# Every engine's steps laid out anew in one common order, with identity matmuls at other steps

## The chip, the cores and the metric

The kernel runs as one program on all 8 cores of one Trainium2 chip. The metric is the time of one execution on the device, in microseconds, of the slowest core. Each core has five engines that run side by side and meet through semaphores: PE (TensorE, matmul), DVE (VectorE), ACT (ScalarE), POOL (GpSimd) and SP (SyncE, which here issues the DMAs).

## What is computed

A residual stream x of 2 x 512 tokens x 128 features goes through four layers, each with a cross attention to 77 context tokens and a feed-forward part. Cut to its last lines, the reference is:

```python
x = x + L0_xattn(layernorm(x), ctx, mask)      # 16 heads of 8, softmax, then fc_w
x = x + L0_ffn(layernorm(x), W1, W2)           # ternary weights: clip(round(W / mean|W|))
x = x + L1_xattn(layernorm(x), ctx, ...)       # 16 heads of 64, projections from and to 128
x = x + L1_ffn(layernorm(x), gate, up, down)   # inputs, hidden and weights rounded to nvfp4 in blocks of 16
x = x + L2_xattn(layernorm(x), ctx, mask, ...) # 16 heads of 8 with projections
x = x + L2_ffn(layernorm(x), ...)              # four transformer layers, below
x = x + L3_xattn(layernorm(x), ctx, mask)      # one head of 128
x = x + L3_ffn(layernorm(x), ...)              # sparse mixer: 2 of 8 experts, 512 wide
```

L2_ffn is the bulk: four times RMS norm, attention over the 512 tokens (16 query heads of 64, 4 key/value heads, RoPE, causal softmax), then RMS norm and a mixture of 8 experts of 256, of which each token takes 2. All is in float32. Where more than one pass of TensorE is needed for its precision, an operand is split into a high and a low part and multiplied in three passes (high x high, high x low, low x high).

## The kernel before

Cores 0 to 3 take batch element 0 and cores 4 to 7 element 1. Up to the last of the four transformer layers each core does all 512 tokens (four tiles of 128, in two halves h = 0 and 1). In the last of them it does queries for its own 128 tokens only, and the output stage (L3_xattn and L3_ffn) is for those tokens alone.

The stages are numbered s: 0 is L0's cross attention, 1 the ternary feed-forward, 2 L1's "full" attention, 3 the nvfp4 feed-forward, 4 L2's cross attention; then come the four transformer layers. `transformer_steps()` (L119) lists all work up to the output stage as **steps**, each a part and a key: `("context_rows", 4, 3)` is the scores of tile 3 in stage 4. `PLACES` (L410) gives each of some 2150 steps its place in one common order, `in_places()` (L609) sorts them into `STEPS`, and each engine walks `STEPS` in its own loop (L1194 POOL, L1732 PE, L1995 ACT, L2568 DVE) and issues what it has to do for that step. So `PLACES` says in which order each engine meets its work. A step waits only for what it needs, by a semaphore whose value is its count in that order (`number`, L665), and an engine can't pass a step that still waits.

Two things hang on the order. PSUM banks are taken in turns in the order of the steps (`SPARE_USERS` banks 4 and 7, `WIDE_USERS` banks 3 and 5, L651), each user waiting until the reader of the second-last one is done. And `FILL` (L635) names steps ahead of which PE runs identity matmuls of 128x512 in bf16 into a bank that is about to be overwritten (`fill`, L1271, `keep_busy`, L1266, recorded as L1269); their result is never read. The order of the DMAs on SP's queue is written out apart from `STEPS` (L1054 onwards).

The steps that the change and the prediction speak of:

- `context_rows(s, t)`: scores of a tile against the 77 context tokens on PE (L1332, and L1333 for the mask); `context_max(s, t)`: their maxima on DVE (L2173, L2174); `maxima(s, h)`: their turning on PE (L1341); `context_scores`, `context_values` on PE (L1352 to L1355, L1367), `context_probs` on ACT.
- `masks(s)` on DVE (L2144, L2145 for s = 0; L2149, L2150 for s = 4); the latter wait for the loads of stage 4. `weights4_high` and `weights4_low`: splitting stage 4's weights (ACT L2046).
- `place`: the context's values spread over the heads (DVE L2160). `spread` is its PE part (L1313).
- `absolute_max3`, `matrix_max3`, `scales3` on DVE (L2266, L2271, L2277 to L2294): block scales of the nvfp4 weights. `scale_weights3`, `round_weights3` on POOL (L1173, L1178 to L1180) and `binades3` on DVE (L2301, L2302) round them.
- `ln_stats`, `ln_norm` (DVE L2112, L2122), `ln_rsqrt` (POOL L1157, L1158), `ln_features` (PE L1299): layer norm.
- `probs2`, `values2_out` (ACT L2027, L1896), `scores2`, `stage_out` (PE L1452; L1384, L1405 for s = 2): full attention. `gate3(t)` (PE L1493), `turn3` (PE L1502), `quantise_hidden3` (DVE L2240 to L2261), `add`: nvfp4 feed-forward.
- `features`, `project`, `rotate`, `rope`, `high`, `low`, `rows` (PE L1568), `max` (DVE L2497), `shift` (POOL L1240), `block` (PE L1598 to L1605), `probs` (ACT L1974), `values` (PE L1630): attention of the transformer layers. `project` is PE L1290 to L1292.
- The output stage after the last step, on PE: the experts of the last transformer layer (L1711, L1723), `turn_x3` (L1826, L1829), `turn_probs3` (L1832, L1834), `turn_xn3` (L1837, L1839), then the experts of L3_ffn (again L1723 and L1711).

The heart of `fill` and the walk of the steps:

```python
def fill(part, key, taken):
    n = FILL.get((part,) + key, 0)
    if n and taken < len(SPARE_USERS):
        wait_read(SPARE_USERS, *SPARE_USERS[taken])
        keep_busy(n, bank[spare_bank(SPARE_USERS[taken][0], *SPARE_USERS[taken][1])])
    return taken + ((part, key) in SPARE_TURNS)
```

Of the kernel before, what the change touches and what calls it, by code (L numbers as in the profile page):

```python
# [118 lines left out]
def transformer_steps():  # L119
# [292 lines left out]
    "context_high": (0, 147),
    "ln_stats": (2, 7, 73, 107, 114, 156, 239, 286, 298, 349, 368, 460),
    "ln_rsqrt": (3, 10, 77, 109, 119, 157, 242, 289, 301, 352, 369, 463),
    "keys_high": (5, 205),
    "ln_norm": (4, 12, 85, 110, 123, 159, 247, 292, 303, 354, 371, 509),
    "x_high": (8, 19, 91, 117, 130, 163, 306, 357),
    "ln_features": (6, 16, 88, 115, 128, 162, 304, 356),
    "context_low": (13, 230),
    "x_low": (9, 21, 93, 120, 131, 169, 308, 358),  # L420
    "constants": (51,),
    "keys_low": (15, 232),
    "context_rows": (11, 22, 31, 39, 315, 321, 367, 372),
    "spread": (18, 25, 27, 195, 224, 226),
# [1 line left out]
    "maxima_out": (32, 55, 326, 382),
    "place": (23, 29, 33, 198, 227, 233),
    "maxima": (30, 53, 325, 381),
    "context_scores": (34, 36, 42, 44, 47, 60, 62, 71, 74, 79, 328, 329, 332, 333, 343, 386, 391, 394, 404, 410),
    "absolute_sums": (14,),  # L430
    "context_probs": (37, 40, 45, 48, 50, 64, 69, 75, 80, 82, 330, 331, 334, 337, 346, 390, 396, 406, 413, 415),
# [2413 lines left out]
```

## Time and profile before

| what | us |
|---|---|
| median of 3 runs (lowest, highest) | 721.45 (719.92, 722.83) |
| the profiled execution's own time | 722.61 |
| its span, core 6, the slowest | 720.5 |
| spans of the 8 cores | 714.7 to 720.5 |
| PE busy in the span | 629.3 |
| DVE, ACT, POOL busy | 525.3, 337.6, 276.5 |

The span runs from the first to the last instruction of a core; the execution's own time has some 2 us around it. PEclk or "clock" is the granted clock of TensorE as a share of 2.4 GHz: 0.50 is the lower level, 1.2 GHz. A row of the timeline gives the start, the length, the engine, the line and, in brackets, how long the engine was idle just before and what ended that. The chain of waits is followed back from the last instruction.

### The profile page before, as it was taken

To read this page: it belongs to the slowest core of one execution; us is meant where nothing else is said; L and a number is where in the kernel's file an instruction comes from. 1 tells how busy PE (TensorE), PEld (TensorE's weight loads), DVE (VectorE), ACT (ScalarE), POOL (GpSimd) and SP (SyncE) were. 2 spreads that over 40 slices of the span, in tenths; PEclk is the share of its full clock that TensorE was granted. 3 is DMA by queue.
4 is the path that set the end of the run, shared out by engine and by line. 5 is a ranking of instruction groups with operands and counts; after the bars stand their busy time and mean duration, and the time that the engine had idled before them with its cause. 6 is when DMAs were issued, how large, how long until landed. Compare 5 with 4: busy or idle time off the path is not lost. (4 is left out here: it accounts for less than half of the span.)

```text
span 720.5 us, 16053 instructions; the slowest of 8 cores (714.7 to 720.5 us)
## 1 busy us (share of the span) xinstructions
PE 629.3 (87%) x5873; PEld 533.4 (74%) x5878; DVE 525.3 (73%) x1432; ACT 337.6 (47%) x741; POOL 276.5 (38%) x387
## 2 busy tenths in 40 slices
PE   4598798469888889999999889999999999798878
PEld 2497675237767787779899778989987779556768
DVE  4357866967887798988589998866999645864543
ACT  2134365014546555775445676663566532453321
POOL 5255622221565326756104667630346410441000
PEclk9799999799999999999999999999999999789979
DMA  7400000002050000000051000003200005600320
GB/s 204 119 0 2 0 2 1 0 0 96 2 176 30 26 1 15 16 1 31 2 159 44 15 14 2 2 31 104 74 28 27 2 31 145 206 1 2 108 68 5
DMA packets 13286, 32.31 MB, mean 45 GB/s; under 512 B 2917, under 2 KB 6143, under 8 KB 13082
## 3 DMA queue, kind: packets, MB, share of 16 engines
q1 hardware_dynamic: 13210, 31.28, 14.1%
q8 instruction: 49, 0.80, 0.5%
q14 instruction: 27, 0.22, 0.1%
HBM read 31.21 MB, written 0.07 MB: 43 GB/s over the span
## 5 line engine op out<-in xcount | busy, mean ns | idle before, releaser
L1974 ACT ACTIVATE probs_block<-psum 128x512 f32<-128x512 f32 x136 | 79.1, 598 | 68.7 <-PE psum L1605 61.5
L2497 DVE TENSOR_REDUCE negmax<-psum 128x2 f32<-128x1024 f32 (+3 forms) x104 | 87.1, 847 | 21.4 <-PE psum L1578 9.0
L1240 POOL TENSOR_TENSOR q_shift<-ident,negmax 64x256 fp32r<-64x256 f32 x104 | 66.8, 643 | 78.3 <-issue 36.9
L1227 POOL TENSOR_TENSOR rot_sin<-rot_sin,rope 128x256 f32<-128x256 f32 x80 | 62.3, 778 | 72.7 <-DVE rot_sin L2470 71.5
L1630 PE MATMUL psum<-v_ones,probs_block 128*64 128x65 f32 x2176 | 75.0, 224 | 3.5 <-ACT probs_block L1974 2.9
L1630 PEld LDWEIGHTS psum<-v_ones,probs_block 128*64 128x64 f32 x2176 | 68.0, 138 | 13.4 <-ACT probs_block L1974 5.9
L2485 DVE TENSOR_TENSOR q_parts<-rot_cos,q_parts 64x256 fp32r<-64x256 f32 (+1 forms) x112 | 63.8, 570 | 7.9 <-ACT q_parts L1966 5.7
L1228 POOL TENSOR_TENSOR rot_cos<-rot_cos,rot_sin 128x256 f32<-128x256 f32 (+1 forms) x88 | 66.0, 750 | 6.9
L1568 PE MATMUL psum<-k_high,q_parts 128*128 128x512 f32 (+3 forms) x208 | 56.5, 355 | 13.2 <-DVE negmax L2497 10.4
L1605 PE MATMUL psum<-q_shift,k_low 128*128 128x512 f32 x136 | 57.8, 425 | 3.7 <-POOL q_shift L1240 3.4
L1598 PE MATMUL psum<-q_parts,k_high 128*128 128x512 f32 x136 | 59.7, 439 | 0.6 <-ACT probs_block L1974 0.3
L1290 PE MATMUL psum<-x_high,w_high 128*128 128x256 f32 x192 | 57.0, 297 | 1.3 <-DVE hmo L2532 0.6
L1965 ACT CAST q_shift<-rot_cos 64x256 fp32r<-64x256 f32 (+1 forms) x112 | 43.6, 389 | 25.0 <-POOL rot_cos L1228 23.7
L1220 POOL TENSOR_TENSOR rstd<-var_eps,half_power 128x2 f32<-128x2 f32 (+1 forms) x15 | 10.7, 713 | 115.6 <-DVE var_eps L2351 115.6
L1292 PE MATMUL psum<-x_low,w_high 128*128 128x256 f32 x192 | 54.3, 283 | 0.0
L1291 PE MATMUL psum<-x_high,w_low 128*128 128x256 f32 x192 | 54.2, 282 | 0.0
L2078 ACT ACTIVATE sil<-psum 128x512 f32<-128x512 f32 x48 | 28.7, 597 | 52.8 <-PE psum L1292 52.7
L1568 PEld LDWEIGHTS psum<-k_high,q_parts 128*128 128x128 f32 x208 | 33.5, 192 | 24.6 <-issue 18.1
L1697 PE MATMUL psum<-stream,hmo 128*128 128x128 f32 x384 | 49.2, 277 | 0.6 <-DVE y L2541 0.6
L1697 PEld LDWEIGHTS psum<-stream,hmo 128*128 128x128 f32 x384 | 45.9, 192 | 1.0 <-DVE hmo L2532 0.9
L2532 DVE TENSOR_TENSOR hmo<-psum,sil 128x512 f32<-128x512 f32 x48 | 32.8, 686 | 18.6 <-ACT sil L2078 13.8
L1966 ACT CAST q_parts<-rot_cos 64x256 fp32r<-64x256 f32 (+1 forms) x112 | 43.3, 387 | 0.7
(385 smaller groups left out, 1583.7 us busy)
## 6 DMA issues: line engine op xcount, KB each, us to landing
stream<-in_expert_w SPq DMA_DIRECT2D x32, 384.0 KB, 3.7
stream<-in_expert_w SPq DMA_DIRECT2D x8, 768.0 KB, 6.3
aw<-in_attn_w SPq DMA_DIRECT2D x16, 224.0 KB, 2.5
wo_sb<-in_wo SPq DMA_DIRECT2D x4, 512.0 KB, 3.4
rope<-in_rope SPq DMA_DIRECT2D x1, 1024.0 KB, 6.2
nv_space<-in_nvw SPq DMA_DIRECT2D x1, 768.0 KB, 11.1
work<-in_l1wq SPq DMA_DIRECT2D x1, 512.0 KB
work<-in_l1wk SPq DMA_DIRECT2D x1, 512.0 KB
```

Source lines behind the costliest of these rows:

```text
L1227: link(pool.tensor_tensor(to_s, to_s, angle, ALU.mult))
L1228: pool.tensor_tensor(to_c, to_c, to_s, ALU.add).then_inc(rope_done, 1)
L1240: ins = pool.tensor_tensor(q_shift[HD:P, g, :, cols], ident[mine, mine].unsqueeze(1).broadcast_to([HD, HPG, HD]), negmax[mine, i % 3, :].u ...
L1290: pe.matmul(to, w[0], x_high[:, cols], start=True, stop=False)
L1568: pe.matmul(to, q_parts[:, g, 2 * pair + e, query_cols_in_half(l, qt)], k_high[:, g, 0:n], start=e == 0 or not pair_in_bank(i), stop=False)
L1598: pe.matmul(to, k_high[:, g, tok(kb)], q, start=True, stop=False)
L1605: pe.matmul(to, k_low[:, g, tok(kb)], q_shift[:, g, :, query_cols_in_half(l, qt)], start=False, stop=True).then_inc(block_full, 1)
L1630: mm = pe.matmul(bank[5 + i % 2][mine, h * VC:(h + 1) * VC], probs_block[:, b % PBUFS, tok(h)][:, mine], v_ones[:, g, kb, :], start=first ...
L1697: mm = pe.matmul(bank[output_bank(l, h, e, n)][:, tok(t)], hmo[:, n % 2, c * HS + t * P:c * HS + (t + 1) * P], stream[:, e, 2 * FF2 + c * ...
L1974: nc.scalar.activation(probs_block[:, b % PBUFS, :], bank[2 + b % SBUFS], ACT.Exp).then_inc(block_exp, 1)
L2485: ins = nc.vector.tensor_tensor(head[other], rotary(rot_c, slot, l, h, j)[mine], head[mine].bitcast(F32), ALU.subtract)
L2497: nc.vector.tensor_reduce(negmax[:, i % 3, 2 * pair:2 * pair + 2], scores, AX.X, ALU.max, negate=True).then_inc(max_done, 1)
```

## The change

`PLACES` gets other numbers for nearly every step of every engine; the steps are the same. `FILL` names other steps: 107 identity matmuls at 14 steps instead of 114 at 18, of which `turn_x3`, `turn_probs3` and `turn_xn3` lie in the output stage (before: `turn_probs3` alone). `values_of2` gets two waits for loads, which stood ahead of it through other steps before. SP's queue of DMAs and the arithmetic stay. A few lines of the table and all of the rest:

```diff
-    "masks": (1, 24),
+    "masks": (2, 299),
...
-    "context_max": (17, 26, 35, 43, 318, 322, 370, 377),
...
-    "absolute_max3": (46,),
+    "absolute_max3": (33,),
...
-    "scales3": (76,),
+    "scales3": (57,),
...
-    "weights4_low": (95,),
+    "weights4_low": (225,),
...
-    "weights4_high": (20,),
+    "weights4_high": (221,),
...
 FILL = {
-    ("context_rows", 0, 0): 2, ("ln_features", 2, 1): 11, ("values2", 1, 5): 1, ("gate3", 1): 1, ("input3", 1): 14,
-    ("gate3", 3): 20, ("turn3", 2): 3, ("context_turn", 4, 0): 3, ("context_rows", 4, 3): 9, ("maxima", 4, 1): 5,
-    ("context_scores", 4, 1, 4): 1, ("features", 0, 1, 0): 5, ("project", 0, 1, 1, 0): 2, ("features", 2, 1, 1): 14,
-    ("features", 3, 0, 1): 7, ("project", 3, 0, 1, 0): 6, ("features", 3, 1, 2): 6, ("turn_probs3",): 4,
+    ("context_rows", 0, 0): 1, ("ln_features", 2, 1): 8, ("input3", 1): 15, ("maxima", 4, 0): 19, ("features", 0, 0, 0): 5,
+    ("features", 0, 1, 0): 5, ("features", 2, 1, 1): 11, ("features", 3, 0, 1): 7, ("project", 3, 0, 1, 0): 6,
+    ("project", 3, 1, 2, 1): 5, ("features", 3, 1, 2): 6, ("turn_x3",): 4, ("turn_probs3",): 5, ("turn_xn3",): 10,
 }
...
             def values_of2(n):
                 to = take_wide("values_of2", (n,))
+                pe.wait_ge(ld_c, 32)
+                pe.wait_ge(ld_1, 80)
                 pe.matmul(to[0:SC, :], ctxT[:, :], l1wv[:, n * 512:(n + 1) * 512], start=True, stop=True).then_inc(prepared, 1)
```

In the changed file a line up to some 640 has its old number, one from there to `values_of2` its old number less one, and one after it its old number plus one.

**DVE, the first context attention.** Tiles named mask_rows<-mask_f and bias_m<-mask4T_f are `masks(4)`; nvb_weights<-nv_space and wmax are `absolute_max3`. Before:

```order
L2173 TENSOR_REDUCE negmax_at<-psum 128x12
L2174 TENSOR_REDUCE negmax_at<-psum 128x4
L2129 TENSOR_TENSOR x_low<-psum,x_high 128x256
L2160 TENSOR_TENSOR valB<-psum,head_of_pair 128x4x128
L2149 TENSOR_SCALAR mask_rows<-mask_f 128x308
L2150 TENSOR_SCALAR bias_m<-mask4T_f 77x512
L2173 TENSOR_REDUCE negmax_at<-psum 128x12
L2174 TENSOR_REDUCE negmax_at<-psum 128x4
L2160 TENSOR_TENSOR valB<-psum,head_of_pair 128x4x128
L2160 TENSOR_TENSOR valB<-psum,head_of_pair 128x2x128
```

And in the changed kernel:

```order
L2174 TENSOR_REDUCE negmax_at<-psum 128x12
L2175 TENSOR_REDUCE negmax_at<-psum 128x4
L2161 TENSOR_TENSOR valB<-psum,head_of_pair 128x4x128
L2130 TENSOR_TENSOR x_low<-psum,x_high 128x256
L2174 TENSOR_REDUCE negmax_at<-psum 128x12
L2175 TENSOR_REDUCE negmax_at<-psum 128x4
L2161 TENSOR_TENSOR valB<-psum,head_of_pair 128x4x128
L2161 TENSOR_TENSOR valB<-psum,head_of_pair 128x2x128
L2604 TENSOR_SCALAR wrec<-psum 128x2
L2606 RECIPROCAL wrec<-wrec 128x2
L2267 TENSOR_REDUCE nvb_weights<-nv_space 128x96
L2268 TENSOR_REDUCE wmax<-nvb_weights 128x3
```

`masks(4)` stood between the first `place` and the second `context_max`; it has gone from here to the layer norm of stage 4, and `context_max(0, 1)` and the second `place` move up, with `absolute_max3` now before `context_max(0, 2)`.

**PE, end of the nvfp4 feed-forward and start of stage 4.** L1493 is `gate3` and `up3`, L1269 the identity matmuls. Before, ahead of tile 3's `gate3` up to the first `maxima` (the rows of `context_rows` are alike for both tiles and are shown once):

```order
L1290 MATMUL psum<-x_high,l2wq_high 128x256
L1291 MATMUL psum<-x_high,l2wq_low 128x256
L1292 MATMUL psum<-x_low,l2wq_high 128x256
L1269 MATMUL psum<-ident_bf 128x512 x20
L1493 MATMUL psum<-wT_bf,xqT_bf 128x512
L1332 MATMUL psum<-kB_high,x_high 128x462
L1333 MATMUL psum<-mask_rows,ident_bf 128x462
L1332 MATMUL psum<-kB_high,x_high 128x462
L1333 MATMUL psum<-mask_rows,ident_bf 128x462
```

```order
L1333 MATMUL psum<-mask_rows,ident_bf 128x308
L1269 MATMUL psum<-ident_bf 128x512 x3
L1502 MATMUL psum<-ident_bf,hq_bf 128x128 x4
L1341 MATMUL psum<-ident,negmax_at 112x128 x2
L1352 MATMUL psum<-x_high,kB_high 128x256
```

And in the changed kernel, the same two pieces:

```order
L1289 MATMUL psum<-x_high,l2wq_high 128x256
L1290 MATMUL psum<-x_high,l2wq_low 128x256
L1291 MATMUL psum<-x_low,l2wq_high 128x256
L1494 MATMUL psum<-wT_bf,xqT_bf 128x512
L1331 MATMUL psum<-kB_high,x_high 128x462
L1332 MATMUL psum<-mask_rows,ident_bf 128x462
L1331 MATMUL psum<-kB_high,x_high 128x462
L1332 MATMUL psum<-mask_rows,ident_bf 128x462
```

```order
L1332 MATMUL psum<-mask_rows,ident_bf 128x308
L1268 MATMUL psum<-ident_bf 128x512 x19
L1340 MATMUL psum<-ident,negmax_at 112x128 x2
L1351 MATMUL psum<-x_high,kB_high 128x256
L1352 MATMUL psum<-x_high,kB_low 128x256
```

The 20 identity matmuls ahead of `gate3(3)` and the 3 ahead of `turn3(2)` are gone, 19 stand ahead of `maxima(4, 0)`, and `turn3(2)` (hq_bf, x4) comes later, after the first scores.

**PE, the output stage.** stream is an expert's weights, hmo its hidden values. Before:

```order
L1711 MATMUL psum<-stream,hmo 128x128 x4
L1826 MATMUL psum<-ident,x 128x128
L1829 MATMUL psum<-ctx3T,xnT 128x77
L1269 MATMUL psum<-ident_bf 128x512 x4
L1832 MATMUL psum<-ident,probs 77x128
L1834 MATMUL psum<-ctxR,probs3T 128x128
L1837 MATMUL psum<-ident,xn 128x128
L1839 MATMUL psum<-router,xnT 128x8
L1723 MATMUL psum<-xnT,stream 128x128 x16
```

And in the changed kernel:

```order
L1712 MATMUL psum<-stream,hmo 128x128 x4
L1268 MATMUL psum<-ident_bf 128x512 x4
L1827 MATMUL psum<-ident,x 128x128
L1830 MATMUL psum<-ctx3T,xnT 128x77
L1268 MATMUL psum<-ident_bf 128x512 x5
L1833 MATMUL psum<-ident,probs 77x128
L1835 MATMUL psum<-ctxR,probs3T 128x128
L1268 MATMUL psum<-ident_bf 128x512 x10
L1838 MATMUL psum<-ident,xn 128x128
L1840 MATMUL psum<-router,xnT 128x8
L1724 MATMUL psum<-xnT,stream 128x128 x16
```

Four identity matmuls come ahead of `turn_x3`, one more ahead of `turn_probs3`, and ten ahead of `turn_xn3`.

## Rows read from the trace of the kernel before

**Rows 1.** The page, part 1: busy time of each engine, share, instructions

```profile
PE 629.3 (87%) x5873; PEld 533.4 (74%) x5878; DVE 525.3 (73%) x1432; ACT 337.6 (47%) x741; POOL 276.5 (38%) x387
```

**Rows 2.** Span and mean granted clock of each core

```profile
core 4: 714.7 us, clock 0.969
...
core 6: 720.5 us, clock 0.957
```

**Rows 3.** Windows: us, busy PE PEld DVE ACT POOL (instructions), PEclk, DMA share, GB/s

```profile
180.00:600.00 420.00, 392.10 (x4162) 346.41 (x4162) 342.86 (x944) 236.00 (x526) 189.59 (x263) 1.00 0.12 37
```

**Rows 4.** Timeline, first context attention, core 6: start, length, engine, line, what ended its wait

```profile
17.20 0.31 PE L1333 MATMUL psum<-mask_rows,ident_bf 128*128 128x308 bf16 x1
...
24.60 0.32 DVE L2149 TENSOR_SCALAR mask_rows<-mask_f 128x308 bf16<-128x308 f32 x1 [7.53 <-DMA mask4T_f<-in_mask2T]
...
25.17 1.11 DVE L2173 TENSOR_REDUCE negmax_at<-psum 128x12 f32<-128x924 f32 x1
...
26.81 0.43 PE L1341 MATMUL psum<-ident,negmax_at 128*112 128x128 f32 x1 [7.84 <-DVE negmax_at L2174]
```

**Rows 5.** DMA issues: what, queue, count, KB, us from issue to landing

```profile
nvs<-in_nvs SPq DMA_DIRECT2D x1, 1.0 KB, 11.7
...
8.74 0.65 SPq L1055 DMA_DIRECT2D nvs<-in_nvs  x1
```

**Rows 6.** Busy time by windows around the half clock

```profile
29.00:33.00 4.00, 4.00 (x20) 3.81 (x18) 1.74 (x4) 0.60 (x1) 1.42 (x2) 0.50 0.00 0
33.00:37.00 4.00, 4.00 (x31) 3.56 (x31) 2.80 (x3) 1.80 (x3) 3.92 (x4) 1.00 0.03 6
```

**Rows 7.** Timeline, the weight scales ahead of the layer norm

```profile
48.21 0.15 DVE L2277 RECIPROCAL gscale<-psum 128x3 f32<-128x3 f32 x1
...
52.43 1.88 DVE L2122 TENSOR_SCALAR xn<-x,mean_var,rstd 128x128 f32<-128x128 f32 x2
...
54.45 0.41 PE L1299 MATMUL psum<-ident,xn 128*128 128x128 f32 x2 [0.63 <-DVE xn L2122]
```

**Rows 8.** Timeline, rounding of the nvfp4 weights

```profile
68.14 0.43 DVE L2302 TENSOR_SCALAR nv_space<-nv_space 128x512 f32<-128x512 f32 x1
...
71.65 2.37 PE L1452 MATMUL psum<-keyB,work 128*128 128x154 f32 x16 [0.93 <-ACT work L1876]
...
72.84 1.38 POOL L1178 TENSOR_TENSOR nv_space<-nv_space 128x512 f32<-128x512 f32 x1 [0.36 <-DVE nv_space L2302]
...
73.13 1.38 DVE L2302 TENSOR_SCALAR nv_space<-nv_space 128x512 f32<-128x512 f32 x1
```

**Rows 9.** Timeline of ACT, end of the full attention's first half

```profile
105.58 1.24 ACT L2027 ACTIVATE probs_space<-probs_space 128x1232 f32<-128x1232 f32 x1
...
106.72 0.37 ACT L1896 COPY outs<-psum 128x256 f32<-128x256 f32 x1
```

**Rows 10.** Timeline, the 20 identity matmuls on core 6

```profile
148.76 6.17 PE L1269 MATMUL psum<-ident_bf 128*128 128x512 bf16 x20
...
156.32 1.12 DVE L2173 TENSOR_REDUCE negmax_at<-psum 128x12 f32<-128x924 f32 x1 [1.42 <-PE psum L1333]
```

**Rows 11.** The same matmuls on core 5

```profile
148.81 4.49 PE L1269 MATMUL psum<-ident_bf 128*128 128x512 bf16 x20
```

**Rows 12.** Waits of PE from 180 to 600 us: in total, times, longest

```profile
PE psum L1568 <- DVE negmax L2497: 10.1, 16, 1.3
```

**Rows 13.** Windows, last layer, core 6, then core 4

```profile
627.00:637.00 10.00, 9.12 (x28) 5.68 (x27) 6.85 (x21) 4.66 (x11) 5.03 (x11) 0.50 0.00 0
...
627.00:637.00 10.00, 8.75 (x92) 5.33 (x91) 7.24 (x17) 5.61 (x14) 5.74 (x10) 0.96 0.01 2
```

**Rows 14.** Timeline of PE, output stage

```profile
691.69 0.47 PE L1837 MATMUL psum<-ident,xn 128*128 128x128 f32 x1 [2.46 <-DVE xn L2735]
```

**Rows 15.** Chain of waits, output stage

```profile
693.12 6.33 PE psum L1723 x32
...
703.02 1.79 PE psum L1723 x16
```

More of the change, by code:

```diff
@@ L410 @@
 PLACES = {
-    "masks": (1, 24),
[L412 to L424, printed above, removed]
-    "context_max": (17, 26, 35, 43, 318, 322, 370, 377),
[L426 to L431, printed above, removed]
@@ L602 @@
-    "own_low": (1995,),
-    "select": (1988,),
-    "own_add": (2110, 2121, 2136, 2148),
-    "own_wo": (2107, 2119, 2133, 2147),
+    "masks": (2, 299),
+    "context_high": (0, 158),
+    "ln_stats": (3, 7, 77, 101, 114, 150, 236, 286, 297, 347, 368, 460),
+    "ln_rsqrt": (5, 9, 80, 103, 120, 151, 239, 288, 300, 350, 370, 465),
+    "keys_high": (4, 203),
+    "ln_norm": (6, 15, 83, 108, 124, 153, 244, 291, 302, 352, 371, 526),
+    "x_high": (10, 20, 89, 113, 127, 157, 305, 355),
+    "ln_features": (8, 18, 86, 110, 126, 156, 303, 354),
@@ new lines @@
+    "context_low": (1, 166),
+    "x_low": (11, 23, 90, 117, 129, 164, 308, 356),
+    "constants": (54,),
+    "keys_low": (12, 224),
+    "context_rows": (14, 22, 29, 49, 316, 320, 366, 372),
+    "spread": (16, 24, 26, 191, 220, 223),
+    "context_max": (17, 25, 38, 52, 318, 321, 369, 376),
+    "maxima_out": (30, 59, 326, 382),
+    "place": (21, 27, 31, 199, 229, 231),
+    "maxima": (28, 56, 325, 380),
+    "context_scores": (35, 36, 39, 43, 46, 60, 61, 65, 68, 75, 327, 328, 334, 340, 345, 386, 391, 394, 403, 416),
@@ new lines @@
+    "absolute_sums": (13,),
+    "context_probs": (37, 40, 42, 47, 50, 62, 64, 69, 73, 79, 330, 331, 337, 344, 349, 390, 396, 398, 424, 429),
+    "context_values": (41, 51, 53, 58, 63, 71, 78, 82, 84, 85, 332, 336, 338, 348, 351, 399, 405, 408, 435, 440),
+    "mean": (19,),
+    "mean_scale": (32,),
+    "context_normal": (66, 88, 353, 446),
+    "context_features": (72, 94, 359, 451),
+    "context_turn": (70, 91, 357, 449),
+    "query_weights_high": (81,),
+    "absolute_max3": (33,),
+    "stage_out": (74, 96, 105, 145, 226, 279, 295, 343, 362, 454),
@@ new lines @@
+    "values_of2": (87, 100),
+    "add": (76, 98, 112, 147, 233, 282, 296, 346, 365, 457),
+    "ternary": (34, 44),
+    "values_of2_out": (92, 109),
+    "turn_max3": (45,),
+    "query_weights_low": (95,),
+    "matrix_max3": (48,),
+    "spread_max3": (55,),
+    "ternary_up": (93, 99, 119, 121),
+    "scales3": (57,),
+    "relu": (97, 102, 122, 125),
[39 rows of a table added]
+    "aw_high": (312, 342, 285, 361, 648, 655, 794, 844, 1214, 1234, 1319, 1361, 1754, 1799, 1777, 1908),
+    "aw_low": (335, 358, 367, 381, 661, 782, 816, 883, 1251, 1337, 1342, 1390, 1760, 1837, 1828, 1912),
@@ new lines @@
+    "ones_beside_values": (393,),
+    "low": (404, 407, 410, 436, 441, 452, 463, 487, 519, 513, 523, 534, 584, 593, 596, 654, 657, 676, 735, 746, 762, 768, 792,
[4 rows of a table added]
+    "values_out": (466, 423, 599, 733, 820, 999, 1174, 1261, 1338, 1473, 1716, 1763, 1890, 1939, 2035, 2036),
+    "rows": (413, 422, 426, 431, 445, 459, 477, 484, 504, 506, 511, 514, 527, 530, 546, 548, 677, 684, 690, 695, 703, 711,
[5 rows of a table added]
+    "max": (421, 425, 430, 438, 468, 476, 494, 499, 507, 510, 517, 521, 536, 538, 550, 554, 680, 687, 693, 698, 707, 713, 725,
[5 rows of a table added]
@@ new lines @@
+    "out": (490, 528, 531, 552, 555, 573, 585, 588, 765, 789, 833, 836, 871, 906, 934, 943, 958, 987, 1010, 1013, 1035, 1037,
+        1046, 1049, 1276, 1281, 1322, 1364, 1405, 1411, 1449, 1475, 1500, 1501, 1533, 1535, 1553, 1555, 1564, 1567, 1798,
+        1823, 1857, 1873, 1880, 1904, 1918, 1921, 2099, 2109, 2133, 2146),
+    "w_high": (562, 595, 610, 613, 616, 628, 631, 650, 1083, 1087, 1090, 1099, 1118, 1125, 1128, 1136, 1595, 1599, 1611, 1619,
+        1623, 1632, 1643, 1650),
+    "wo": (591, 965, 1050, 1486, 1568, 1924),
@@ L606 @@
+    "own_low": (1996,),
+    "select": (1990,),
+    "own_add": (2107, 2122, 2138, 2148),
+    "own_wo": (2105, 2113, 2135, 2147),
 }
```

122 lines of the change are left out of this document (46 added, 76 removed), and 178 rows, old and new, of the table PLACES.

## The prediction

> **What bounds the kernel now.** I read the page first: PE is busy for 629.3 of 720.5 us [rows 1], so the most that any order can take from it, were PE never idle at the same clock, is 91.2 us, and the question is where those lie. Then the cores: the slowest, core 6, takes 720.5 us at a mean clock of 0.957, and core 4 takes 714.7 us at 0.969 with the same instructions [rows 2]. Part of the time is thus TensorE's clock. Then the windows: from 180 to 600 us PE is busy for 392.10 of 420.00 us at clock 1.00 [rows 3]. These are the transformer layers; only 27.9 us of idle time are left in them, and their matmuls are the same after the change. The other 63 us of idle time lie in the 180 us ahead of them and the 120 behind. There the chains through DVE, ACT and POOL set the end, and the order in which DVE meets its work matters. So I went through the timeline of these parts.
>
> **1. The wait for stage 4's masks.** `context_rows(0, 1)` ends on PE at 17.20 + 0.31 = 17.51 us, but `context_max(0, 1)` starts on DVE at 25.17. Ahead of it in DVE's order stands `masks(4)`, which waits 7.53 us for a DMA until 24.60; PE idles 7.84 us before `maxima(0, 0)` at 26.81 [rows 4]. In the changed order `masks(4)` stands in stage 4's layer norm, where its loads landed over 100 us ago, and its 0.3 + 0.4 us lie beside POOL's `ln_rsqrt`, for which DVE has to wait there; uncovered they would cost 0.7. ACT's `weights4_high`, which waited for the same loads, moves behind the first stages too. `context_max(0, 1)` can start at 17.55. Gain 25.17 - 17.55 = 7.6 us. What is late next: `absolute_max3` moves ahead of `context_max(0, 2)` and waits for the loads of the nvfp4 weights and their scales. The later one was issued at 8.74 us and landed 11.7 us on, at 20.4 [rows 5]; SP's queue is unchanged. `context_max(0, 1)` and the two places of `place` behind it keep DVE until some 20.5 us, so this wait costs nothing, and if the landing slipped it would cost that slip alone. Bounds: 5 (the next load is 2.6 us late) to 7.8 us (PE's whole idle time).
>
> **2. The half clock behind that wait.** After PE has idled 7.84 us its clock is 0.50 up to 33 us and 1.00 from there: 20 matmuls end in the 4.00 busy us before 33, 31 in the 4.00 busy us behind [rows 6]. From its restart at 26.81 to 33.0 are 6.2 us; at the rate behind, the same work takes 6.2 x 20/31 = 4.0. Gain 2.2 us. Bounds: 0 (DVE sets the pace there anyway) to 3.1 (half of 6.2). I take 2.2, since PE shows no idle time in 29 to 37.
>
> **3. `scales3`.** It holds DVE from 48.21 to 52.43, ahead of stage 1's `ln_norm`, and PE idles 0.63 us before the `ln_features` behind it at 54.45 [rows 7]. It moves ahead of the first `context_normal`, into a stretch where PE has its own work. Gain 0.6. Bounds: 0.6 the one way; the other way its 4.2 us could stand before `context_normal(0, 0)` instead, and cost 1.
>
> **4. `binades3` beside `round_weights3`.** The same 128x512 operation on DVE takes 0.43 us at 68.14 and 1.38 us at 73.13, beside POOL's L1178 of 1.38 us at 72.84 [rows 8], right before `shift2(0)`. `round_weights3` moves behind stage 2's first normalisation, so the `binades3` run alone. Gain: 1.38 - 0.43 = 0.95 at most; `scores2(0)` ends at 71.65 + 2.37 = 74.02, and the `binades3` ahead of `shift2(0)` at 73.13 + 1.38 = 74.51, so I take 0.5. The Trainium skill (SBUF — State Buffer, "Who interferes with whom") has DVE's two-port operations and GpSimd's share one port pair, held exclusively for a whole instruction. The rows agree in size (1.38 is about one 0.43 and a good part of the neighbour), and by that rule other DVE work beside the moved `round_weights3`, `keys_high(4)` above all, would wait up to one POOL operation: 1.3 us more instead of 0.5 less. I keep +0.8 as the bad end.
>
> **5. End of the full attention, first half.** On ACT `values2_out(0, 7)` starts at 106.72, behind `probs2(3)` of 1.24 us from 105.58 [rows 9]. It now comes ahead of it, so up to 1.1 us earlier; `stage_out(2, 0)` needs it. `scores2(2)` on the other hand comes later by about half of that. I take 0.5, bounds 0 and 1.1.
>
> **6. The 20 identity matmuls before `gate3(3)`.** On core 6 they take 6.17 us from 148.76, partly at the lower clock [rows 10], on core 5 4.49 us [rows 11]. DVE is then idle for 1.42 us before `context_max(4, 0)` [rows 10]. With these matmuls gone, `gate3(3)` and `context_rows(4, 0)` come at once, and that wait goes. But DVE has the quantisation of hidden tiles 2 and 3 in this stretch anyway, and 19 matmuls now stand ahead of `maxima(4, 0)`: 19 x 4.49/20 = 4.3 us, where the 20 and 3 were 5.2. So PE's time for them is saved in front, and spent behind, under DVE's work. I take 0.7 us, half of the 1.42 shown. Bounds: 1.4, and on the other side 1.7 lost if the 19 run like core 6's 20 (6.17 - 4.49 = 1.7). A rule speaks against this edit: the Trainium skill (TensorE: Matmul & The Clock Gate, "Part 1: The HAM clock gate") says that the default is the throttled clock and that activity releases it, so what was run ahead of stage 4's scores kept them fast. By it the term turns from -0.7 into +1.7. Core 6 shows its lower clock here in spite of the 20 matmuls, which is why I don't follow it.
>
> **7. The transformer layers from 180 to 600.** The order of `project`, `block`, `max` and the rest shifts by a few places everywhere. PE's waits are small: the largest kind is `rows` for `max`, 10.1 us in 16 waits [rows 12]. Neither side is plain from the order: here a `max` comes sooner, there a `project` stands in front of it. I take 0. Bounds: half of the 10.1 won (-5), as much lost (+5).
>
> **8. The last transformer layer.** From 627 to 637 core 6 runs at clock 0.50 and ends 28 matmuls, core 4 at 0.96 and 92 [rows 13]. The same program falls on either side, so it hangs on little, and a new order and 5 matmuls ahead of `project(3, 1, 2, 1)` may tip it. I take 0 here; the cores' spans give its price, 720.5 - 714.7 = 5.8 [rows 2]. It is a rival.
>
> **9. Output stage.** PE idles 2.46 us before `turn_xn3` [rows 14]; the 32 matmuls behind it take 6.33 us, and later 16 of the same take 1.79 [rows 15], so they ran at the lower clock for most of that time, and would take 3.58: the whole price of it is 2.75. Ten identity matmuls, 2.25 us at core 5's rate, fit into the idle 2.46; at half the rate they take 4.5 and push `turn_xn3` back by 2.0. They make it likelier that the clock is up sooner; I take a quarter of the price, -0.7. Bounds -2.75 and +2.0.
>
> **Sum** against the profiled execution, 722.6 us: -7.6 - 2.2 - 0.6 - 0.5 - 0.5 - 0.7 + 0 + 0 - 0.7 = -12.8, which gives 709.8. The median of the three runs before lies 1.1 us under that execution, so against the median I forecast 721.45 - 12.8 = 708.6.
>
> **Rivals.**
>
> *A. As summed,* 703 to 714: chance 0.58.
>
> *B. The late half clock goes as well.* Core 6 then ends as core 4 does, 5.8 us sooner, and the output stage gains the other 2.05 of its 2.75: 708.6 - 7.9 = 700.7. For it: core 4 runs this stretch fast already [rows 13]. Against it: nothing in the new order shortens the chain just before it. 0.14.
>
> *C. Half is given back.* The early gain is real, but `scales3` delays `context_normal`, the 19 matmuls run slow and the layers lose: +1 and 0.6, +1.7 and 0.7, and 3 of the 5 of step 7, in all +7: 715.6. For it: each gap closed early has other work close behind. 0.18.
>
> *D. Slower: the transformer layers wait more for DVE.* Place: the 48 sweeps of `rows` behind `max`, of which one wait is 1.3 us now [rows 12]. In the new order a three-pass `project` often stands nearer to them, and whatever DVE has to do for it stands ahead of `max`. If each of PE's waits doubled, the 27.9 us of idle time [rows 3] would come on top: 708.6 + 27.9 = 736.5. It decides from 12.8 + 3.6 = 16.4 us more idle time in 180 to 600. Against it: no wait of this kind is over 1.3 us now. 0.05.
>
> *E. The change does nothing,* because the early wait comes back at `absolute_max3` or at `mean_scale` for other loads, and the rest evens out: 721. Against it: the landing times above. 0.05.
>
> **How the numbers follow.** A difference under 0.5%, 3.6 us, can't be told from none. Faster by more, under 717.8: A, B and all but a quarter of C, 0.58 + 0.14 + 0.13 = 0.85. Within: the quarter of C and most of E, 0.09. Slower: D and a rest of E, 0.06. The range leaves out D, E, the upper edge of C and the far end of B: 699 to 718.
>
> **What would show it.** Right: no DMA wait over 1 us on DVE or ACT from 12 to 40 us; `context_max(0, 1)` near 17.6 and `maxima(0, 0)` near 19.5; no clock of 0.50 from 22 to 33; PE busy again by 9 to 10 us more densely up to 60 us, so `ln_features(1, 0)` at some 44 instead of 54.45; `context_max(4, 0)` about 12 us sooner; 392 busy and some 28 idle us over the same steps of the layers; the 32 matmuls of the output stage in under 6.33 us. Wrong: a new wait on DVE before `context_max(0, 2)`; the 19 matmuls in over 6 us; idle time of the layers over 33 us; the 32 matmuls later by more than they are shorter.

## The result, and the profile after

| what | us |
|---|---|
| the changed kernel, 4 runs | 701.5, 702.24, 714.73, 715.34 (median 708.49) |
| the kernel before, 4 runs | 719.51 to 722.83 (median 720.68) |
| ratio, after to before | 0.9736 (0.9692 to 0.9779) |
| the profiled execution, and its span | 702.24; 700.2, core 2 |

In the two runs over 714 the cores 6 and 7 ran at a mean clock of 0.93 to 0.94 and the others at 0.97 to 0.985; the ratio leaves such disturbed runs out, on both sides. By the ratio the change takes 720.68 x 0.0264 = 19.0 us away, with 16 to 22 as the interval; forecast were 12.8. The direction is as forecast, the size is half as much again. It lies where rival B has it, 700.7, but by another sum, as the part on the prediction shows.

The cores of the changed kernel, each with its span and its mean granted clock; they lie within 2.1 us of each other, where the old ones were 5.8 apart [rows 2]:

```profile
core 0: 698.1 us, clock 0.975
...
core 2: 700.2 us, clock 0.980
...
core 6: 700.1 us, clock 0.969
core 7: 699.9 us, clock 0.969
```

Its page, part 1 (PE's busy time) and the granted clock in 40 slices. PE is busy 8.8 us less than before [rows 1]:

```profile
PE 620.5 (89%) x5871; PEld 527.6 (75%) x5871; DVE 520.7 (74%) x1432; ACT 337.7 (48%) x741; POOL 276.7 (40%) x387
...
PEclk9999999799999999999999999999999999999998
```

Where the time lies shows a table of stretches. Each is from one step's first instruction on PE to the next one's (its identity matmuls counted with it), in us, taken on every core of one profile and averaged over the 8 cores. "The end" is that of the last computation; the store of the result, some 2 us more, is left out. e11 is a second profile of the changed kernel.

| up to | before | after | e11 | forecast for the stretch |
|---|---|---|---|---|
| first `ln_features` | 9.9 | 10.6 | 11.7 | 0 |
| `maxima(0, 0)` | 16.8 | 10.2 | 9.9 | -7.6 |
| `ln_features(1, 0)` | 27.2 | 24.6 | 24.2 | -2.8 |
| `gate3(0)` | 66.0 | 66.0 | 66.0 | -1.0 |
| `stage_out(3, 0)` | 19.0 | 20.1 | 19.9 | 0 |
| `features(0, 1, 0)` | 99.3 | 99.9 | 100.4 | -0.7 |
| `rows(48, 0)` | 383.9 | 377.4 | 377.3 | 0 |
| `rows(50, 0)` | 19.2 | 13.8 | 14.1 | 0 |
| `features(3, 1, 2)` | 22.9 | 23.3 | 23.3 | 0 |
| the end | 51.7 | 51.9 | 48.2 | -0.7 |
| all | 715.7 | 697.7 | 695.0 | -12.8 |

**The start.** A timeline of the changed kernel, core 2. `context_max(0, 1)` (L2174, 19.48) now waits for PE and no DMA, and `absolute_max3` (L2267, 22.65) waits for nothing. `keys_high(0)` (L1021), which has come ahead of the layer norm, keeps POOL's `var_eps` at 1.34 us:

```profile
7.57 1.41 DVE L1021 TENSOR_TENSOR kB_high<-kc_high,head_of_feature 128x1232 fp32r<-128x1232 f32 x1
7.75 1.34 POOL L1156 TENSOR_SCALAR var_eps<-mean_var 128x2 f32<-128x2 f32 x1 [1.03 <-DVE mean_var L2116]
...
18.96 0.48 PE L1332 MATMUL psum<-mask_rows,ident_bf 128*128 128x308 bf16 x1
...
19.48 1.12 DVE L2174 TENSOR_REDUCE negmax_at<-psum 128x12 f32<-128x924 f32 x1 [1.72 <-PE psum L1332]
...
21.80 0.63 PE L1340 MATMUL psum<-ident,negmax_at 128*112 128x128 f32 x2
...
22.65 1.73 DVE L2267 TENSOR_REDUCE nvb_weights<-nv_space 128x96 f32<-128x1536 f32 x1
```

And windows of the same core. The record has the granted clock at 1.00 in both, but `context_rows`' L1332 of 308 columns takes 0.48 us at 18.96, above, where the kernel before has 0.31 at 17.20 [rows 4], and the same L1352 of `context_scores` takes 0.42 us at 24.57 and 0.28 at 25.37. So the array ran at its lower level up to 25 us here, whatever the record says. (The counts of the two windows, 20 and 36, are of matmuls of different widths and show it less well.)

```profile
24.57 0.42 PE L1352 MATMUL psum<-x_high,kB_low 128*128 128x256 f32 x1
...
25.37 0.28 PE L1352 MATMUL psum<-x_high,kB_low 128*128 128x256 f32 x1
```

```profile
22.00:26.00 4.00, 4.00 (x20) 2.99 (x19) 3.89 (x7) 0.44 (x2) 3.00 (x3) 1.00 0.89 252
26.00:30.00 4.00, 4.00 (x36) 3.97 (x35) 0.22 (x2) 1.95 (x4) 3.83 (x4) 1.00 0.06 20
```

**The layers.** The stretch from `features(0, 1, 0)` to `features(3, 0, 1)`, before and after: 371.27 us with 20.3 idle, and 364.64 with 17.0 idle.

```profile
239.82:611.09 371.27, 350.96 (x3766) 314.32 (x3767) 299.49 (x821) 205.46 (x451) 153.09 (x213) 1.00 0.12 37
```

```profile
232.52:597.16 364.64, 347.61 (x3760) 312.36 (x3758) 294.70 (x820) 205.67 (x451) 153.54 (x213) 1.00 0.12 37
```

PE's waits in it, after. `rows` waited 10.1 us in 16 waits for `max` [rows 12]; now it is 3.7 in 10, and 1.5 us more go to POOL's `shift`:

```profile
PE psum L1569 <- DVE negmax L2498: 3.7, 10, 0.6
PE psum L1606 <- POOL q_shift L1239: 2.2, 5, 1.0
```

**The last layer.** Core 6 of the changed kernel in 605 to 623, the stretch that answers to [rows 13]: the clock is 1.00 from 613 to 623, where it was 0.50 from 627 to 637. All 8 cores show it. The counts, 100 matmuls against 28, say less: 64 of the 100 are one `values` step of short matmuls at 620.00, which in the kernel before lies behind the window of [rows 13], at 639.55, and takes 2.09 us in both.

```profile
605.00:613.00 8.00, 6.04 (x26) 3.78 (x25) 6.92 (x18) 4.10 (x15) 6.36 (x11) 0.85 0.50 164
613.00:623.00 10.00, 9.37 (x100) 6.55 (x101) 7.43 (x21) 7.36 (x19) 4.43 (x8) 1.00 0.01 2
...
620.00 2.09 PE L1631 MATMUL psum<-v_ones,probs_block 128*64 128x65 f32 x64
```

**Stage 4.** DVE in the changed kernel: `masks(4)` (to 139.01) lies in the wait for `rstd`, as forecast. The wait of 1.42 us before `context_max(4, 0)` [rows 10] is 0.84 now, but `query4_low` (143.18) waits 1.24, and both stand ahead of the quantisation of hidden tiles 2 and 3, which ends at 161.77, 21.9 us behind the start of `ln_norm(4, 0)`:

```profile
138.60 0.41 DVE L2151 TENSOR_SCALAR bias_m<-mask4T_f 77x512 fp32r<-77x512 f32 x1
139.92 0.60 DVE L2123 TENSOR_SCALAR xn<-x,mean_var,rstd 128x128 f32<-128x128 f32 x2 [0.91 <-POOL rstd L1157]
...
143.18 0.48 DVE L2654 SCALAR_TENSOR_TENSOR x_low<-psum,l2bqk,x_high 128x256 fp32r<-128x256 f32 x1 [1.24 <-ACT x_high L2051]
...
145.17 1.12 DVE L2174 TENSOR_REDUCE negmax_at<-psum 128x12 f32<-128x924 f32 x1 [0.84 <-PE psum L1332]
...
161.08 0.69 DVE L2262 TENSOR_TENSOR hq_bf<-nv_space,nvb 128x512 bf16<-128x512 f32 x1
```

**The output stage.** Core 6: the ten identity matmuls before `turn_xn3` (670.20), and the 32 matmuls behind, in 4.53 us; the chain before had 6.33 for them [rows 15]:

```profile
667.55 2.80 PE L1268 MATMUL psum<-ident_bf 128*128 128x512 bf16 x10
670.20 0.36 PE L1838 MATMUL psum<-ident,xn 128*128 128x128 f32 x1
...
671.20 4.53 PE L1724 MATMUL psum<-xnT,stream 128*128 128x128 f32 x32
```

In e7 (below) they take 3.82 at clock 1.00; here the granted clock is 0.81 from 660 us to the end on this core, and from 680 on all 8:

```profile
680.00:690.00 10.00, 10.00 (x78) 10.00 (x77) 3.25 (x8) 1.79 (x3) 0.00 (x0) 0.81 0.00 0
```

### The profile page after: what moved, and what is told of

It reads as the page before. It is cut to its first block and busy times, and to the rows that moved or that the text cites. A ratio compares the mean times of both kernels' runs of the same rounds, so it can differ in the third digit from the quotient of the medians.

```text
span 700.2 us, 16045 instructions; the slowest of 8 cores (698.1 to 700.2 us)
## 1 busy us (share of the span) xinstructions
PE 620.5 (89%) x5871; PEld 527.6 (75%) x5871; DVE 520.7 (74%) x1432; ACT 337.7 (48%) x741; POOL 276.7 (40%) x387
## 5 line engine op out<-in xcount | busy, mean ns | idle before, releaser
L2486 DVE TENSOR_TENSOR q_parts<-rot_cos,q_parts 64x256 fp32r<-64x256 f32 (+1 forms) x112 | 58.6, 523 | 9.1 <-ACT q_parts L1967 7.0
L1569 PE MATMUL psum<-k_high,q_parts 128*128 128x512 f32 (+3 forms) x208 | 54.2, 343 | 8.3 <-DVE negmax L2498 5.7
L1219 POOL TENSOR_TENSOR rstd<-var_eps,half_power 128x2 f32<-128x2 f32 (+1 forms) x15 | 11.1, 737 | 116.2 <-DVE var_eps L2352 116.2
L1569 PEld LDWEIGHTS psum<-k_high,q_parts 128*128 128x128 f32 x208 | 33.3, 188 | 17.1 <-issue 13.3
```

The source lines that it names most:

```text
L1569: pe.matmul(to, q_parts[:, g, 2 * pair + e, query_cols_in_half(l, qt)], k_high[:, g, 0:n], start=e == 0 or not pair_in_bank(i), stop=False)
L2486: ins = nc.vector.tensor_tensor(head[other], rotary(rot_c, slot, l, h, j)[mine], head[mine].bitcast(F32), ALU.subtract)
```

## The experiments

Each ratio is to runs of the kernel before on the same chip: e1 to e4, e5 to e8 and e9 to e12 each share a chip. "The early part" are places 0 to 382 (all up to the first projections), the layers 383 to 1997, the last part the rest; at 383 and 1998 both orders have done the same set of steps, so that they can be joined there.

### e1: the three late steps alone

```diff
 the kernel before, in its order
- masks(4) behind place(0, 0); weights4_high at place 20, weights4_low at 95
+ masks(4) behind ln_stats(4, 0); weights4_high behind values2_out(0, 7), weights4_low behind stage_out(2, 0)
```

> The kernel before with one edit of the order: masks(4) goes behind ln_stats(4, 0), and weights4_high and weights4_low go to the end of the full attention's first half. Theory (steps 1 and 2 of the prediction stand by themselves): 7.6 and 2.2 us less, about 711, no DMA wait on DVE at 24.60, ln_features(1, 0) some 8 to 10 us sooner. Rival (the early gain needs the whole new order, since another wait is right behind): under 3 us.

Measured: 0.9862 (0.9823 to 0.9902), 9.9 us less; forecast for these two steps 9.8. `ln_features(1, 0)` starts on PE at 44.4 on average over the cores, 53.9 before. The timeline of core 7: `context_max(0, 1)` at 17.51 and `maxima(0, 0)` at 19.16, against 25.17 and 26.81 [rows 4], with the clock up:

```profile
17.16 0.31 PE L1336 MATMUL psum<-mask_rows,ident_bf 128*128 128x308 bf16 x1
...
17.51 1.12 DVE L2178 TENSOR_REDUCE negmax_at<-psum 128x12 f32<-128x924 f32 x1 [0.71 <-PE psum L1336]
...
19.16 0.41 PE L1344 MATMUL psum<-ident,negmax_at 128*112 128x128 f32 x2 [0.23 <-DVE negmax_at L2179]
```

Moving three steps gives some 10 us by itself, where the whole change gives 19. The other early moves don't add to it, as e2 shows.

### e2, e3, e4: one part new, the rest old

```diff
 e2: + places 0 to 382 new, rest old      e3: + places 383 to 1997 new, rest old      e4: + places from 1998 and output stage new, rest old
```

> The first 383 places (all up to the first projections of the transformer layers) in the new order with its identity matmuls, everything behind in the old order with the old ones. Theory: the trace of the change is 7.3 us ahead at features(0, 1, 0), so this gives about 714, and the last layer's half clock stays on most cores. Rival (the late half clock goes because the whole comes at other times): about 708.

> Places 383 to 1997 (the transformer layers up to the last one's queries) in the new order, what stands before and behind in the old. Theory: the trace of the change gains 6.6 us between features(0, 1, 0) and features(3, 0, 1), so about 715, with PE's idle time in the layers some 6 us less. Rival (that gain comes from what the early part hands over): within 2 us of the kernel before.

> Places from 1998 and the output stage (the last layer's attention, with 5 new identity matmuls before project(3, 1, 2, 1), and 19 in the output stage) in the new order, all ahead in the old. Theory (the new order there keeps the clock up): 6 to 7 us less, about 714, clock of 0.9 or more on all cores where core 6 had 0.50. Rival (the half clock went because of when things come, not in which order): within 2 us of the kernel before, and the half clock as before on six of the cores.

Measured: e2 0.9931 (0.9898 to 0.9964), 5.0 us; e3 0.9890 (0.9860 to 0.9919), 7.9 us; e4 0.9915 (0.9887 to 0.9944), 6.1 us. The product is 0.9738, and the whole change 0.9736, which is well inside the intervals (0.003 on each part): within them the parts add up, and nothing is left over. In e4's profile cores 0 to 3 have the clock at 0.82 to 0.83 in the last stretch, which is some 3 us longer on them, so its 6.1 may be too low. All three rivals fall. The layers gain by themselves (e3: `rows` waits 3.8 us for `max`, its stretch to `rows(48, 0)` averages 377 us; over the layers PE idles 16.7 us where it was 20.3, 3.6 less and not the 6 of the theory), and the last part by itself gives 13.8 us from `rows(48, 0)` to `rows(50, 0)` on 7 of 8 cores, with all ahead of it old. And the early part, new, gives 5 us where e1 gives 10 with three steps: by this the rest of its new order costs 5. Measured behind the other two parts it is less: the changed kernel's two profiles reach `features(0, 1, 0)` 3.3 and 4.1 us later than e7's.

### e5, e6, e12: the 5 identity matmuls before `project(3, 1, 2, 1)`

```diff
 e5: the changed kernel      e6: the kernel before       e12: e7 (below)
-    ("project", 3, 1, 2, 1): 5,                         # e5 and e12
+    ("project", 3, 1, 2, 1): 5,                         # e6
```

> The changed kernel without its 5 identity matmuls before project(3, 1, 2, 1). Theory (they bring the clock back after it has fallen in the last layer's first projections): the clock stays at 0.50 to some 625 us on most cores and 5 to 6 us come back, about 707. Rival (the new order of the last layer does it): within 1 us of the changed kernel's 701.6.

> The kernel before with one edit: 5 identity matmuls before project(3, 1, 2, 1), order untouched. Theory: 5 to 6 us less than before, about 715.5, and no stretch of 0.50 from 625 to 637. Rival (the place in the old order or the old order itself doesn't let it work): within 1.5 us of before or slower by their 1 to 2 us.

> e7 without the 5 identity matmuls before project(3, 1, 2, 1). Theory (the last layer's order brings rows(48, 0) to rows(50, 0) from 17.5 to 19.9 us down to 14.5 to 17.4, and these 5 the rest, down to 13.8): 14.5 to 17.4 us on most cores and up to 3.6 us slower than e7, 698 to 700. Rival (they do nothing, as e5's time says): 13.8 us and e7's time.

Measured: e5 0.9737 (0.9712 to 0.9762), the changed kernel's own ratio. e6 gave no ratio; its two lowest runs, 718.82 and 718.95, lie some 2.5 us under the 721.4 of before, between its theory (5 to 6 us) and its rival (1.5 or less). e12 0.9674 (0.9646 to 0.9703), e7's own. From `rows(48, 0)` to `rows(50, 0)` the mean of the 8 cores is 19.2 us before, 17.5 with the five alone (e6), 16.0 with the order alone (e5; 14.5 to 17.6), and 13.8 with both (on all 8 cores in the changed kernel, on 7 in e7 and in e11). My theory for e5, that the five do it all, falls: the order takes 3.2 us of the stretch and the five the other 2.2. Nor is it the clock alone. In e6 four cores have it at 1.00 from 625 to 637 and still take 16.6 to 16.7, so at full clock the new order is worth 2.8 to 2.9. The 13.8 isn't sure even with both: two cores each of e8 and e9 and five of e10 take 16.3, and on core 0 of e10 the clock is at 0.50 from 606 to 614 in spite of the five:

```profile
606.00:610.00 4.00, 3.45 (x13) 2.29 (x12) 2.94 (x7) 1.77 (x6) 2.83 (x5) 0.50 0.00 0
```

The theory of e12 holds for the stretch (15.4 to 17.0; 14.1 on average in e7). In total, the 2 us of the five show neither in e12 nor in e5, and why is open. In e12, core 0, the clock comes back without the five between 610 and 620, 6 to 16 us into the stretch; on core 6 before it came back at 637, 13 us into it [rows 13]:

```profile
600.00:610.00 10.00, 7.00 (x23) 4.91 (x24) 7.32 (x19) 4.57 (x16) 6.66 (x12) 0.56 0.31 109
610.00:620.00 10.00, 10.00 (x89) 6.81 (x89) 6.15 (x16) 7.21 (x18) 3.33 (x7) 0.76 0.01 2
620.00:630.00 10.00, 9.87 (x117) 7.08 (x115) 7.88 (x23) 5.66 (x16) 5.94 (x10) 1.00 0.01 2
```

### e7: e1's early part, the change's rest

```diff
 the changed kernel
-  places 0 to 382 and their identity matmuls as changed
+ places 0 to 382 and their identity matmuls as in e1
```

> Up to place 383 the order and the identity matmuls of e1 (the kernel before with masks(4), weights4_high and weights4_low moved late), behind it the new order with its identity matmuls. Theory (the three parts add up, and the new early order costs 5 us against e1's): 720.7 x 0.9862 x 0.989 x 0.9915 = 697, 4 to 5 us under the changed kernel. Rival (e1's fast run had something else for it): 701 to 702.

Measured: 0.9674 (0.9638 to 0.9711), 697.2 us by the ratio, 697 expected. It beats the kernel before, and with e12 it has the lowest ratio of all; but against the changed kernel (0.9736, and 0.9700 in e11) the intervals overlap. What speaks for it is that its cores reach `features(0, 1, 0)` at 227 to 229 us, the changed kernel's in its two profiles at 230 to 235, and that behind this step the two have the same order.

### e8: `scales3` behind `context_normal(0, 0)`

```diff
-    "scales3": (57,),      # ahead of context_normal(0, 0)
+    # right behind context_normal(0, 0)
```

> The changed kernel with scales3 moved from ahead of context_normal(0, 0) to right behind it. Theory (its 4.2 us on DVE hold back context_normal and with it stage 1): context_turn(0, 0) 3 to 4 us sooner against maxima(0, 0), and 1 to 4 us of it left at the end, 698 to 701. Rival (context_normal waits for PE there anyway): no change, 701.6.

Measured: 0.9800 (0.9778 to 0.9823), 4.6 us slower than the changed kernel (7.2 against its ratio in e11). Both theories fall. `context_normal(0, 0)` does wait for PE (its L2185 starts at 39.72, 16.9 us behind `maxima(0, 0)`; in the changed kernel 16.8), so there was nothing to win. But `context_turn(0, 0)` on PE (L1378) now waits 3.10 us for `scales3`, which ends at 44.63: `spread_max3` and `context_turn(0, 0)` both take turns on banks 4 and 7, with `maxima(0, 1)` between them, so they share a bank, and it comes free only when `scales3` has read it. PE's clock then falls to 0.50 behind the wait, and `ln_features(1, 0)` comes 29 to 34 us behind `maxima(0, 0)` instead of 24 to 26.

```profile
39.72 0.36 DVE L2185 RECIPROCAL ctx_rec<-psum 128x32 f32<-128x32 f32 x1 [4.85 <-PE psum L1370]
...
44.42 0.21 DVE L2299 TENSOR_SCALAR nvb_weights<-nvb_weights 128x96 f32<-128x96 f32 x1
...
44.69 0.69 PE L1378 MATMUL psum<-ident,ctx_out 128*128 128x128 f32 x2 [3.10 <-DVE nvb_weights L2299]
```

### e9: the output stage's identity matmuls as before

```diff
 e7
-    ("turn_x3",): 4, ("turn_probs3",): 5, ("turn_xn3",): 10,
+    ("turn_probs3",): 4,
```

> e7 (which ended its output stage in 48.2 us from features(3, 1, 2) on all cores) with the output stage's identity matmuls as before: none ahead of turn_x3 and turn_xn3, 4 ahead of turn_probs3. Theory (they keep the clock from falling to 0.50 ahead of the last experts): that stretch takes 50.9 to 51.9 us again, so 2.7 to 3.7 us slower than e7, about 700.5. Rival (the last part's order or the earlier hand-over does it): 48.2 as in e7.

Measured: 0.9711 (0.9683 to 0.9738), 2.7 us slower than e7 by the ratios, whose intervals overlap. The last stretch takes 50.3 to 51.3 us on the 8 cores, 48.2 on all 8 in e7: the theory holds. Core 4 of e9, timeline of PE: a wait of 2.47 us before `turn_xn3`, then 32 matmuls in 6.17 us, and 16 in 1.95 later. The granted clock falls before that wait begins: it is 0.82 on average from 664 to 668, where PE is busy for 2.62 of 4 us, and the two matmuls behind `turn_probs3` at 667.34 take 0.80 us, in e7 0.49. In the next two windows it is 0.50.

```profile
667.34 0.80 PE L1839 MATMUL psum<-ctxR,probs3T 77*128 77x128 f32 x2 [0.35 <-ACT probs3T L2097]
670.60 0.47 PE L1842 MATMUL psum<-ident,xn 128*128 128x128 f32 x1 [2.47 <-DVE xn L2740]
...
671.88 6.17 PE L1728 MATMUL psum<-xnT,stream 128*128 128x128 f32 x32
...
678.79 1.95 PE L1728 MATMUL psum<-xnT,stream 128*128 128x128 f32 x16
```

```profile
664.00:668.00 4.00, 2.62 (x10) 1.25 (x9) 1.16 (x6) 1.67 (x5) 0.80 (x2) 0.82 0.56 210
668.00:672.00 4.00, 1.18 (x5) 0.75 (x4) 1.17 (x4) 1.05 (x3) 0.78 (x2) 0.50 0.00 0
672.00:676.00 4.00, 4.00 (x20) 4.00 (x20) 2.37 (x15) 0.32 (x1) 0.00 (x0) 0.50 0.00 0
```

And in e7, core 5: ten identity matmuls fill that wait, after nine in the two before it, and the 32 take 3.82. Which of the three places is needed no run shows.

```profile
665.02 2.32 PE L1272 MATMUL psum<-ident_bf 128*128 128x512 bf16 x10
667.65 0.33 PE L1842 MATMUL psum<-ident,xn 128*128 128x128 f32 x1 [0.30 <-DVE xn L2740]
...
668.58 3.82 PE L1728 MATMUL psum<-xnT,stream 128*128 128x128 f32 x32
```

The Trainium skill (TensorE: Matmul & The Clock Gate, "Part 1: The HAM clock gate") has the throttled clock as the default, which activity releases; e9 and e7 agree, with 6.17 against 3.82 us for the same 32 matmuls.

### e10: two early pieces undone

```diff
 the changed kernel
- keys_high(0) ahead of ln_norm(0, 0); places 296 to 382 new, 19 identity matmuls before maxima(4, 0)
+ keys_high(0) behind ln_norm(0, 0); what is left up to place 382 in the old order, 20 before gate3(3)
```

> The changed kernel with two pieces undone: keys_high(0) stands behind ln_norm(0, 0) again, and from the end of stage 3's first half to place 383 the order and the identity matmuls are the old ones (20 before gate3(3), none before maxima(4, 0)). Theory: the first ln_features starts at some 9.6 us and not 10.3 to 10.9, and 1.4 to 3 us come back between ln_features(1, 0) and features(0, 1, 0); together about 699. Rival (the 5 us between e1 and e2 lie in the clock of the first 25 us alone): 700.5 to 701.6, with the stretch to features(0, 1, 0) as in the changed kernel, 185 to 187 us.

Measured: 0.9691 (0.9665 to 0.9717), against 0.9700 of the changed kernel on the same chip; the two can't be told apart. The first `ln_features` starts at 9.6 on average (10.6 and 11.7 in the changed kernel's two profiles), of which the next stretch takes most back (11.0 instead of 10.2 and 9.9). From `stage_out(3, 0)` to `features(0, 1, 0)`, the piece whose order is the old one again, it is 100.0 us, where the changed kernel has 99.9 and 100.4 and e7 99.1. So the start costs 1 us, as expected, and little of it is left behind the next stretch; stage 4's order is worth 0.4 at most, and its theory falls. What makes the new early order dearer than e1's lies in several places, by the profiles of the changed kernel and e7: 1 to 2 at the start, 1 in `gate3(0)` to `stage_out(3, 0)`, 0.7 between `ln_features(1, 0)` and `gate3(0)` (66.0, e7 65.3), 0.8 to 1.3 from `stage_out(3, 0)` on, less 0.1 to 0.8 between the start and `ln_features(1, 0)`; no one step holds it, and beyond the start its cause is open.

### e11: the changed kernel again

> The changed kernel itself once more. Its first profile has the granted clock at 0.81 on all cores in the last 20 to 40 us, and 50.9 to 52.9 us from features(3, 1, 2) to the end, where e5, e7 and e8 have 48.2 at 1.00. Theory (0.81 is the chip's and not this order's): 48.2 us in this profile, and a span of 695 to 697. Rival (this order brings it on): 0.81 and 51 to 53 again.

Measured: 0.9700 (0.9672 to 0.9729), and 48.2 to 48.4 us in the last stretch on the 8 cores: the theory holds for the clock. The span of 695 to 697 does not: six cores take 695.2 to 697.2, but cores 6 and 7 take 698.3 and 701.7. These two reach the first `ln_features` only at 13.3 and 13.6 us, and core 7 takes 16.3 from `rows(48, 0)` to `rows(50, 0)`. The window that showed 0.81:

```profile
680.00:690.00 10.00, 10.00 (x91) 9.88 (x90) 5.28 (x18) 2.39 (x4) 0.00 (x0) 1.00 0.01 2
```

So 0.81 doesn't come with this order each time. It was there in that one execution, on cores 0 to 3 of e4's, and on cores 2 and 3 of e3's, whose output stage is the old one.

## Why the prediction was right in its direction, and what was wrong

- **Step 1, the wait for the masks (-7.6): right.** e1 has `context_max(0, 1)` at 17.51, forecast 17.55. In the changed kernel the stretch to `maxima(0, 0)` is 6.6 to 6.9 shorter. On its three fastest cores it takes 9.0 to 9.2 us, the full 7.6 less; on the other five, where the array was still slow, 10.5 to 11.1. So two signs came false on the profiled core: `context_max(0, 1)` came at 19.48 and `maxima(0, 0)` at 21.80, not at 17.6 and 19.5.
- **Step 2, the half clock (-2.2), and step 3, `scales3` (-0.6): right together.** The stretch behind is 2.6 and 3.0 us shorter. In e1, which leaves `scales3` where it was, it is 25.0, so 2.2 shorter: step 2 by itself. That `scales3` could hold `context_normal` (the bad end of step 3) was wrong: e8 shows that it holds a PSUM bank instead.
- **The start: missed.** I had costed the new order of `keys_high(0)` and `context_low(0)` at nothing, and it costs 0.7 and 1.8 us in the two profiles (the five profiles with the new start average 10.6 to 11.7, the nine with the old one 9.5 to 9.9). POOL's `var_eps` takes 1.34 us beside DVE's `keys_high` of 1.41, and 0.24 in the kernel before, at 7.78, alone. The Trainium skill (SBUF — State Buffer, "Who interferes with whom") has a DVE operation with two SBUF inputs contend with a GpSimd one that reads SBUF; the trace agrees.
- **Step 4, `binades3` (-0.5): the mechanism right, the gain gone.** All three take 0.43 us now. But `round_weights3` now runs beside the keys of stage 4, whose L1021 takes 2.15 us at 91.89, beside POOL's L1178 of 2.35; in the kernel before it takes 1.38, alone. So it came as the step's bad end had it. **Step 5 (-0.5):** `values2_out(0, 7)` comes ahead of `probs2(3)`, and `stage_out(2, 0)` 2.5 us sooner behind `scores2(2)`; the stretch behind gives 1.4 back. The two steps together, from `ln_features(1, 0)` to `gate3(0)`, give 66.0 before and after: nothing, for a forecast of 1.0.
- **Step 6, the 20 identity matmuls (-0.7): no gain.** The stretch is 0.6 and 1.1 us longer. DVE's wait of 1.42 us before `context_max(4, 0)` shrank to 0.84, and another of 1.24 came in ahead of the same quantisation. e10, with the old order and the 20 back, takes as long, so what I had taken as the gain was worth nothing either way. The 19 did not run slow: on core 2 they take 4.26 us from 148.15 (forecast 4.3), and PE waits 0.78 more for DVE behind them.
- **Step 7, the layers (0, bounds 5 either way): the step that failed.** They gain 6.5 us, out of its bounds. I had taken half of the 10.1 us of waits for `max` as the most that an order could win; 6.4 of them went, and other waits took 3.1 of that back; and PE's busy time in the stretch fell by 3.3, of which 1.2 are 5 identity matmuls fewer, which I had left out. The rest is spread thinly over matmuls whose number is the same; its cause is open. e3 shows that the gain is this part's own, but not which of its moves make it.
- **Step 8, the last layer (0; as rival B 5.8): the half clock went, as in rival B, but its price was read wrongly.** 5.4 us came, on all cores. The 5.8 were the difference of the spans of cores 6 and 4 before. From `rows(48, 0)` to `rows(50, 0)` these differ by 2.3 us only, 20.0 and 17.7; the rest lies elsewhere, most of it ahead of `features(0, 1, 0)`. And core 4 had a clock of 0.50 from 621 to 625 too: its 92 matmuls in [rows 13] include a `values` step of 64 that core 6 does just behind the window. So 13.8 is more than rival B could give. I had said that nothing in the new order shortens the chain just before it; by e5 the order takes 3.2 of them, and the 5 identity matmuls 2.2.
- **Step 9, the output stage (-0.7): mis-sized.** e11 has 3.5 us, of which the identity matmuls make 2.7 by e9. I took a quarter of 2.75; it is about all of it, since the identity matmuls keep the clock up also for `turn_probs3` and what follows. In the first profile 0.81 hid it.

Up to `features(0, 1, 0)` the sum had -12.1, and 6 to 7 came (e2: 5.0); behind it, it had -0.7, and 11 to 15 came. That the total lies in the range is luck in good part, since the misses went both ways. It is luck too that rival B has the measured time: it adds its late gain to the whole early gain, of which only half came, and has nothing for the layers. About half of the early gain was given back, as rival C had it, but for none of its three reasons.

## What to carry to other kernels

Before a table of orders is laid out anew, look for the one step at the head of an in-order engine that waits for a late load: three moved steps gave 10 us here by themselves, and the rest of the new early order gave 3 to 5 back. Join two orders where both have done the same steps, and measure the parts: their ratios multiplied to the whole here, and the best piece of each made the kernel with the lowest ratio, though not clear of noise against the change. And where a buffer or a bank is taken in turns, moving its reader later stalls whoever takes the same bank next, however idle that stretch looks on the reader's own engine.
